# Gate weights loaded once and spread to the partitions by TensorE; the second set's analysis moved behind the first set's norm

## What was changed

- Each gate weight is loaded once, onto 96 partitions (three kinds of detail times 32). The softmax over three outputs needs only differences: outputs 0 and 1 less output 2. GpSimd forms them for the two coarse levels, VectorE for the fine one. TensorE spreads them to the four images by products with `copies`, four unit matrices side by side, 32 rows deep; ScalarE copies the result from PSUM to SBUF. The fine level is spread in two parts, by output. There are two dots a level in place of three, and none is split into parts any more.
- The second set's analysis stands behind the first set's norm, and its images are loaded later. Its half-way results go to `rec[0]` and no longer to `lh`.
- All four weight folds come before the first turn. The second set's logits are summed after group 0's first time step, and its exponential (with two table loads) stands in front of group 0's soft plus.
- In `gains` the sum over the outputs is taken by multiplications with an accumulator, with the level's factor in them.
- The second set's last merge is VectorE's again (`merge` on GpSimd is gone).

```diff
-        WD = [(wd_buf[:, 0:4608], 4, 128), (wd_buf[:, 4608:5760], 2, 64), (wd_buf[:, 5760:6048], 1, 32)]
-        wa_sb = wd_buf[:, 6048:6080]
+        LEVEL = [(4, 128), (2, 64), (1, 32)]
+        FINE, MID, COARSE = (r * c for r, c in LEVEL)
+        SMALL = 2 * (MID + COARSE)
+        KINDS = 3 * RB
...
+        half = (lh[:, :], rec[0])
...
-        def load_detail(queue, l, src, b):
-            queue.dma_start(WD[l][0][b * RB:(b + 1) * RB, :].rearrange("p (k n) -> p k n", k=3),
-                            src.rearrange("(k g n) o -> g k (n o)", k=3, g=RB)).then_inc(wd_loaded[l], 16)
-        def load_fine(queue, k, b):
-            n = 3 * WD[0][1] * WD[0][2]
-            queue.dma_start(WD[0][0][b * RB:(b + 1) * RB, k * n:(k + 1) * n],
-                            wd3.rearrange("(k g n) o -> g k (n o)", k=3, g=RB)[:, k]).then_inc(fine_loaded[k], 16)
+        def load_detail(queue, l, src):
+            n = 3 * LEVEL[l][0] * LEVEL[l][1]
+            queue.dma_start(raw[:, raw_at[l]:raw_at[l] + n],
+                            src.rearrange("(q n) o -> q (n o)", q=KINDS)).then_inc(wd_loaded[l], 16)
+        def difference_views(l):
+            n = LEVEL[l][0] * LEVEL[l][1]
+            w = raw[:, raw_at[l]:raw_at[l] + 3 * n].rearrange("p (n o) -> p o n", o=3)
+            return diff[:, diff_at[l]:diff_at[l] + 2 * n].rearrange("p (o n) -> p o n", o=2), w
         @block.sync
         def _(sp):
             sp.dma_start(img[:, 0:1024], x[0, :, 0:1024]).then_inc(x_loaded0, 16)
             sp.dma_start(img[:, 1024:2048], x[0, :, 1024:2048]).then_inc(x_loaded0b, 16)
-            sp.dma_start(img[:, 2048:3072], x[1, :, 0:1024]).then_inc(x_loaded1, 16)
-            sp.dma_start(img[:, 3072:4096], x[1, :, 1024:2048]).then_inc(x_loaded1b, 16)
-            for b in range(IMG):
-                load_detail(sp, 1, wd2, b)
-            sp.dma_start(par[:, :], params[:, :]).then_inc(par_loaded, 16)
-            for k in range(3):
-                for b in (0, 1):
-                    load_fine(sp, k, b)
+            load_detail(sp, 0, wd3)
...
             for c in range(2):
                 sp.dma_start(wbc[:, c * INNER:(c + 1) * INNER],
                              w_x[c * STATE:(c + 1) * STATE, :]).then_inc(wbc_loaded, 16)
+            sp.dma_start(img[:, 2048:3072], x[1, :, 0:1024]).then_inc(x_loaded1, 16)
+            sp.dma_start(img[:, 3072:4096], x[1, :, 1024:2048]).then_inc(x_loaded1b, 16)
...
+            def differences(l):
+                pool.wait_ge(wd_loaded[l], 16)
+                to, w = difference_views(l)
+                pool.tensor_tensor(out=to, in0=w[:, 0:2], in1=w[:, 2:3].broadcast_to(to.shape), op=SUB)\
+                    .then_inc(diff_ready, 1)
+            differences(2)
+            differences(1)
             deviations(0)
             gate_inputs(0, 0, MT)
-            merge()
             deviations(1)
...
+            def spread_small():
+                pe.wait_ge(copies_ready, 1)
+                pe.wait_ge(diff_ready, 2)
+                for k in range(3):
+                    q = slice(k * RB, (k + 1) * RB)
+                    nc.tensor.matmul(bank(5 + k)[:, 0:SMALL], lhsT=copies[q, :], rhs=diff[q, 2 * FINE:],
+                                     start=True, stop=True)
+                pe.wait_ge(wa_loaded, 16)
+                nc.tensor.matmul(bank(5)[:, SMALL:SMALL + COARSE], lhsT=copies[0:RB, :], rhs=wa_raw,
+                                 start=True, stop=True).then_inc(small_spread, 1)
+            def spread_fine(o):
+                pe.wait_ge(fine_diff_ready, 1)
+                if o:
+                    pe.wait_ge(small_ready, 2)
+                for k in range(3):
+                    q = slice(k * RB, (k + 1) * RB)
+                    last = nc.tensor.matmul(bank(3 * o + k), lhsT=copies[q, :],
+                                            rhs=diff[q, o * FINE:(o + 1) * FINE], start=True, stop=True)
+                last.then_inc(fine_spread, 1)
...
                 time_step(g, 0)
+                if g == 0:
+                    gate_logits(2, 0, 4)
...
+            spread_small()
+            spread_fine(0)
+            spread_fine(1)
             gate_logits(0, 0, 3)
             gate_logits(1, 3, 4)
-            for it in range(3):
+            pe.wait_ge(fine_ready, 2)
+            for it in range(MT):
                 fold_weights(it)
             pe.wait_ge(fold_ready, 2)
             turn(0, (0, 1))
             pe.wait_ge(fold_ready, 3)
             turn(1, (2, 5))
-            fold_weights(3)
             pe.wait_ge(win_loaded, 16)
             pe.wait_ge(xnT_ready, 4)
             project(0, 0, 0)
             project(0, 0, 1)
             fold_means()
-            gate_logits(2, 0, 4)
...
                     silu_x(g + 1)
+                    nc.scalar.preload_act_table_set("natural_log_exp_and_others")
+                    gate_functions(2, 0, 4)
...
-            for b in range(IMG):
-                act.dma_start(wa_sb[b * RB:(b + 1) * RB, :], wa.rearrange("(g n) o -> g (n o)", g=RB))\
-                   .then_inc(wa_loaded, 16)
-            for b in range(IMG):
-                load_detail(act, 2, wd1, b)
-            for k in range(3):
-                for b in (2, 3):
-                    load_fine(act, k, b)
+            load_detail(act, 2, wd1)
+            load_detail(act, 1, wd2)
+            act.dma_start(wa_raw, wa.rearrange("(g n) o -> g (n o)", g=RB)).then_inc(wa_loaded, 16)
+            act.dma_start(par[:, :], params[:, :]).then_inc(par_loaded, 16)
             nc.scalar.preload_act_table_set("natural_log_exp_and_others")
-            act.wait_ge(par_loaded, 16)
-            act.wait_ge(consts_ready, 1)
+            act.wait_ge(small_spread, 1)
+            A(small_view, ps[:, 5 * BANK:].rearrange("p (k n) -> p k n", k=3)[:, :, 0:SMALL], ACT.Copy)\
+                .then_inc(small_ready, 1)
+            A(wa_sb, bank(5)[:, SMALL:SMALL + COARSE], ACT.Copy).then_inc(small_ready, 1)
+            for o in range(2):
+                act.wait_ge(fine_spread, o + 1)
+                A(w_fine[:, 3 * o * FINE:3 * (o + 1) * FINE], ps[:, 3 * o * BANK:3 * (o + 1) * BANK], ACT.Copy)\
+                    .then_inc(fine_ready, 1)
             gate_functions(0, 0, 3)
             gate_functions(1, 3, 4)
...
+            take_fold(3)
             take_turned(0, (0, 1))
             take_turned(1, (2, 5))
-            take_fold(3)
             last_tap(0, 0)
             last_tap(0, 1)
             act.wait_ge(fold_summed, MT + 1)
             A(gw[:, :], bank(DZ[0])[:, 0:P * MT], ACT.Copy).then_inc(fold_ready, 1)
-            gate_functions(2, 0, 4)
...
+                dve.wait_ge(ident_ready, 1)
+                for k in range(3):
+                    q = slice(k * RB, (k + 1) * RB)
+                    last = V.tensor_scalar(copies[q, :].rearrange("p (b n) -> p b n", b=IMG),
+                                           ident[q, q].unsqueeze(1).broadcast_to([RB, IMG, RB]), 1.0, None, MUL)
+                last.then_inc(copies_ready, 1)
...
-                        step(V.tensor_tensor(lh[:, a:b], v[:, 0, a:b], v[:, 1, a:b], ADD))
-                        last = step(V.tensor_tensor(lh[:, n + a:n + b], v[:, 0, a:b], v[:, 1, a:b], SUB))
+                        step(V.tensor_tensor(half[s][:, a:b], v[:, 0, a:b], v[:, 1, a:b], ADD))
+                        last = step(V.tensor_tensor(half[s][:, n + a:n + b], v[:, 0, a:b], v[:, 1, a:b], SUB))
...
+                    if s == 0 and l == 0:
+                        dve.wait_ge(wd_loaded[0], 16)
+                        to, w = difference_views(0)
+                        V.tensor_tensor(to, w[:, 0:2], w[:, 2:3].broadcast_to(to.shape), SUB)\
+                            .then_inc(fine_diff_ready, 1)
...
-            def dot(s, l, o, final=0, part=None):
-                w, rows, cols = WD[min(l, 2)]
+            def dot(s, l, o, final=0):
+                rows, cols = LEVEL[min(l, 2)]
                 n = rows * cols
-                if part is not None:
-                    dve.wait_ge(fine_loaded[part], IMG * 16)
-                elif s == 0 and o == 0:
-                    dve.wait_ge(wd_loaded[l] if l < 3 else wa_loaded, IMG * 16)
+                if s == 0 and l:
+                    dve.wait_ge(small_ready, 2)
+                elif s == 0:
+                    dve.wait_ge(fine_ready, o + 1)
                 at = 3 + 3 * (2 - l) + o if l < 3 else 0
                 if len(wasted[s]) > 1:
                     dve.wait_ge(*wasted[s][-2])
                 waste = (lh[:, :], rec[1])[s].bitcast(bf16)[:, 2048 * (len(wasted[s]) % 2):]
-                if l < 3:
-                    c, wo, m = C[s][l][:, n:4 * n], w.rearrange("p (n o) -> p o n", o=3)[:, o], 3 * n
+                if l == 3:
+                    c, wo, to = C[s][2][:, 0:n], wa_sb, waste[:, 0:n]
                 else:
-                    c, wo, m = C[s][2][:, 0:n], wa_sb, n
-                if part is not None:
```

(104 more changed lines are left out.)

## The computation

```python
img = x[..., 0]                               # (8, 256, 256)
cur = img
for _ in range(3):                            # Haar analysis, three levels
    cur, h, v, d = _dwt2(cur)                 # sums and differences of neighbours, each way
    details.append((h, v, d))
aw = sigmoid(cur.reshape(B, -1) @ Wa + ba)
rec = cur * aw[:, :, None]
for (h, v, d), (Wd, bd) in zip(reversed(details), det_params):
    flat = jnp.stack([h, v, d], axis=1).reshape(B, -1)
    w = softmax(flat @ Wd + bd, axis=-1)      # Wd: (3 * n, 3): three outputs
    rec = _idwt2(rec, h * w[:, 0], v * w[:, 1], d * w[:, 2])
h = rec
h = h + mamba_like(layernorm(h), W_in, conv_w, conv_b, W_x, W_dt, b_dt, A_log, D, W_out)
h = h + ffn(layernorm(h), w1, b1, w2, b2)     # quantised to 127 levels, gelu between
```

## The kernel as it stood

| what | value |
|---|---|
| median of 3 runs | 273.91 us (273.12 to 275.35) |
| the profiled execution's own time | 273.91 us |
| its span in the trace | 272.1 us |
| VectorE (DVE) busy | 239.5 us, 88% |
| TensorE (PE) busy | 216.4 us, 80% |
| ScalarE (ACT) busy | 148.1 us, 54% |
| GpSimd (POOL) busy | 54.9 us, 20% |
| chain that ended last, by engine | PE 50%, DVE 36%, issue 6%, ACT 4% |

### Its profile

The page is one execution under the profiler, slowest core; times in us unless marked ns, Lnnn a source line. Parts: engine busy times, 40 slices in busy tenths (PEclk is TensorE's granted clock), DMA queues, the critical chain, the costliest instruction groups (busy, mean ns, idle before and its releaser), DMA issues.

```text
span 272.1 us, 2461 instructions
## 1 busy us (share of the span) xinstructions
PE 216.4 (80%) x738; PEld 116.3 (43%) x740; DVE 239.5 (88%) x488; ACT 148.1 (54%) x157; POOL 54.9 (20%) x49
## 2 busy tenths in 40 slices
PE   0000497998999999999999989999999639925984
PEld 0000343544444445444444434457888514303662
DVE  4999999999979999659796689999969988998994
ACT  0100002736455599469743699999201449977930
POOL 1000003000046510770331000000020300007991
PEclk9999999999999999999999999999999989985998
DMA  7999990000030001100010100300000000000233
GB/s 230 257 225 257 377 302 0 0 4 0 0 77 0 0 1 39 41 0 1 0 39 0 39 0 2 77 0 0 1 2 0 0 1 0 2 0 1 77 116 119
DMA packets 8350, 15.56 MB, mean 57 GB/s; under 512 B 1648, under 2 KB 3952, under 8 KB 8336
## 3 DMA queue, kind: packets, MB, share of 16 engines
q1 hardware_dynamic: 7408, 14.05, 17.6%
q10 hardware_dynamic: 928, 1.34, 2.4%
HBM read 11.20 MB, written 2.10 MB: 49 GB/s over the span
## 4 chain that ended last, share of the span: by engine, by line
PE 50%; DVE 36%; issue 6%; ACT 4%; DMA 1%; POOL 1%; DVEq 0%; ACTq 0%; POOLq 0%
PE ps L456 24%; PE ps L446 16%; PE ps L474 6%; DVE small L1245 6%; DVE arena L942 3%; DVE small L1003 2%; DVE lh L942 2%; DVE img L1260 2%; DVE wave L1268 2%; PE ps L638 2%; DVE arena L1044 2%; DVE lh L911 1%; DMA img<-in_x 1%; POOL small L349 1%; DVE wave L917 1%
## 5 line engine op out<-in xcount | busy, mean ns | idle before, releaser
L446 PE MATMUL ps<-xnT,winT 128*128 128x512 f32 x128 | 57.2, 595 | 1.3 <-DVE arena L1044 1.3
L456 PE MATMUL ps<-arena,fold 128*128 128x512 f32 x128 | 56.3, 593 | 0.9 <-ACT arena L722 0.9
L1044 DVE SCALAR_TENSOR_TENSOR arena<-ps,par,arena 128x510 f32<-128x510 f32 (+2 forms) x48 | 35.2, 744 | 10.3 <-ACT arena L695 9.1
L456 PEld LDWEIGHTS ps<-arena,fold 128*128 128x128 f32 x128 | 24.2, 190 | 31.4 <-issue 29.7
L446 PEld LDWEIGHTS ps<-xnT,winT 128*128 128x128 f32 x128 | 24.0, 190 | 31.1 <-issue 27.5
L349 POOL TENSOR_TENSOR small<-small 128x4 f32<-128x4 f32 x8 | 8.9, 1112 | 113.7 <-DVE small L1011 113.7
L474 PE MATMUL ps<-woutT,wave 128*128 128x256 f32 x128 | 28.0, 379 | 0.0
L421 PE MATMUL ps<-small,ones_blk 128*128 128x3 f32 (+2 forms) x10 | 2.4, 340 | 30.3 <-DVE lh L942 30.3
L474 PEld LDWEIGHTS ps<-woutT,wave 128*128 128x128 f32 x128 | 24.3, 190 | 4.2 <-issue 1.0
L360 POOL TENSOR_TENSOR arena<-arena,gates 128x512 f32<-128x512 f32 x10 | 13.3, 1361 | 52.8 <-DMA gates<-gate_row 31.8
L1083 DVE TENSOR_TENSOR_SCAN arena<-arena 128x256 f32<-128x256 f32 x32 | 19.9, 675 | 2.0 <-ACT arena L744 1.7
(11 more groups left out here) (122 smaller groups left out, 345.1 us busy)
## 6 DMA issues: line engine op xcount, KB each, us to landing
img<-in_x SPq DMA_DIRECT2D x4, 512.0 KB, 5.6
w_raw<-in_w_t SPq DMA_DIRECT2D x2, 1024.0 KB, 14.4
gates<-gate_row SPq DMA_DIRECT2D x16, 128.0 KB, 2.3
out<-img SPq DMA_DIRECT2D x7, 256.0 KB, 2.1
wave<-in_wd ACTq DMA_DIRECT2D x6, 192.0 KB, 12.2
wave<-in_wd SPq DMA_DIRECT2D x6, 192.0 KB, 13.4
arena<-in_w_x SPq DMA_DIRECT2D x1, 1024.0 KB, 19.1
arena<-in_w_dt_t SPq DMA_DIRECT2D x1, 1024.0 KB, 21.3
```

The source lines that it names most:

```text
L446: last = nc.tensor.matmul(bank(X0 + m % 2 if part == 0 else DZ[m]), lhsT=winT[:, c:c + P], rhs=xnT[:, k * NTOK + g * GRP:k * NTOK + (g + 1 ...
L456: last = nc.tensor.matmul(out, lhsT=w[:, k * stride + at:k * stride + at + P], rhs=xcv[g % 2][:, k * GRP:(k + 1) * GRP], start=k == 0, sto ...
L1044: ins = V.scalar_tensor_tensor(dst[:, :, j:], src[:, :, 0:SIDE - j], w, dst[:, :, j:], MUL, ADD)
```

## A guess before measuring

VectorE bounds the kernel up to the first norm, TensorE soon after. Head start 6.4 us plus convolutions 2.3 us make 8.7 us, less 1.2 us for VectorE's lateness: 266.4 us, 8 in 10 between 263.2 and 270.6.

## On the chip

Faster: a run takes 2.9% less time than it did.

The changed kernel took 267.20 us (median of 4 runs, 265.66 to 267.66) against 274.63 us (273.12 to 275.63) for the kernel before: ratio 0.9712, 95% interval 0.9679 to 0.9744. The profiled execution took 267.66 us, its span is 265.5 us (272.1 before). It was the slowest of the four: it lies 6.25 us under the profiled execution of the kernel before (273.91 us), where the medians lie 7.4 us apart.

The account below looks back on a forecast made before the run.

Parts of the forecast that it names:

- The main mechanism: Ahead of the first norm: the second set's analysis moves behind it, so TensorE's continuous stretch can begin earlier.
- 6.4 us of head start: Before the first norm: the first set's synthesis on VectorE starts 6.4 us earlier, last dot and gains over at 24.5.
- 2.3 us from convolutions in one piece: Behind the first norm: the convolution runs without gate arithmetic between, which gains another 2.3 us.
- 1.2 us of VectorE's lateness: At group 2: VectorE's merge makes the second norm and first recurrence about 2.5 us later against TensorE; 1.2 us taken off.
- The claim that the end is set by VectorE up to the first norm and by TensorE after it: Whole kernel: VectorE sets the end up to the first set's norm, TensorE soon after, almost without idle time from 61.92 us.
- the three spreads of each output: Before the first set's dots: three TensorE products per output that spread the fine weights, put at 2.7 to 5 us.
- 3.5 us from the second weights to the end of the gates: Before the synthesis: second fine weights ready about 21 us, last dot and gains over at 24.5.
- the fine difference: At the start of the added gate weight chain: VectorE's difference of the fine weights, put at about 1.2 us.
- the folds would end just when the norm does and cost nothing: TensorE before the first turn: folds wait for the last dot, end near 40.6 with the norm, and should cost nothing.
- The way to the other side: Half-clock spreads, hand-overs and late folds eat the head start, second norm stalls TensorE: 275.5 us; slower by over 1%: 0.06.
- a late second norm that stalls TensorE: Behind the first norm, in the adverse case: the later second norm stalls TensorE by 4 us.

## Looking back

### Why the prediction was right

The forecast was 266.4 us; 267.2 was measured, a gain of 7.4 us where 7.5 was forecast. The main mechanism was right, but so close a hit is luck. The sum was 6.4 us of head start, 2.3 us from convolutions in one piece, less 1.2 us of VectorE's lateness. By the two traces the head start at TensorE was 9.1 us, 2.8 us of it were lost at once to a lower clock, the convolutions gave 2.0 us and the lateness took 2.0: 6.3 us. The two large errors cancelled (2.7 us too little head start, 2.8 us for a clock that the sum did not have), and the two small ones (0.3 and 0.8 us) did not. The last 1.1 us of the measured gain are the difference between the profiled executions (6.25 us apart) and the medians, and no trace shows where they arise.

**The main cause** is that the first norm, ahead of which TensorE cannot start its long stretch, ended 9.1 us earlier, because 7.3 us of VectorE work for the second set (its analysis) no longer stood in front of it. With that analysis alone put back, TensorE's first turn came 7.8 us later and the kernel took 274.18 us, 0.4% under the kernel before (ratio 0.9965), where the whole change is 2.9% under it (0.9712). The analysis is not free where it now stands, though. With the old gate weights (loaded four times, three dots a level) in the new order the kernel took 277.55 us, 1.1% slower than before. The two halves need each other (time over that of the kernel before):

| | analysis ahead of the first norm | analysis behind it |
|---|---|---|
| old weights and dots | 1.0000 | 1.0111 |
| new weights and dots | 0.9965 | 0.9712 |

The upper left cell is the kernel before. It differs from the other three also in the place of the folds, the logits and the second set's dots, in the sum of `gains` and in the merge on GpSimd. What these are worth alone was not tried.

**The claim that the end is set by VectorE up to the first norm and by TensorE after it** was right for the sum but too simple. Behind the norm TensorE has few waits only as long as VectorE delivers each convolution and the second norm in time. Doing the second set's dots twice, 4.3 us of VectorE with the head untouched, gave the whole gain back: 274.77 us. So most of what the new weights and shorter dots are worth lies there. In front of the norm they bring less. With the analysis put back the synthesis began at 29.45 us against 30.88 in the kernel before, since dots and gates took 4.8 us less but began 3.3 us later. With the analysis behind the norm it began at 22.09 us with the new weights and at 23.66 with the old; the first turn was 3.8 us apart (37.93 and 41.72), because with the old weights the folds also began 3.2 us later and held the turn back. The change shortens a queue that its own move makes longer.

**The head start up to the synthesis** was put at 6.4 us and was 8.8. The last dot and the gates were forecast to end at 24.5 us and ended at 22.1. Two terms were too dear. The forecast took 2.7 to 5 us for the three spreads of each output; all six together took 3.79. They did run at the lower clock level, 1056 ns a record, but the three of an output, which use different rows, started together and took the time of one. And the forecast left 3.5 us from the second weights to the end of the gates; that took 2.5 us (19.55 to 22.09), 1.68 of it the dot, over weights that lie one behind the other. Two terms were too cheap or missing: the fine difference took 1.5 us, not 1.2, and the second half of the first images reached VectorE at 8.08 us (7.44 to 7.57 in the other runs with the new weights) in place of 6.08. The sum left that out; the new loads are the likely reason, which was not tried alone.

**That the folds would end just when the norm does and cost nothing** was half right. They ended 0.44 us before it, with little to spare: their first four records ran at the lower clock level, and with the old gate weights, where they began 3.2 us later and took 16.90 us in place of 15.68, they held the first turn back by 2.2 us. But the fourth fold had filled the time in which ScalarE empties the turned tokens. Without it TensorE was idle for 3.29 us, its granted clock fell to 0.50, and the first projection took 6.42 us in place of 3.60. With 3.4 us of products whose result nobody reads put into that gap the clock stayed at 1.00, the projection took 3.67 us and the kernel 264.44 us. This was the step that failed: the forecast counted the fold as work that only changed its place, and not what its absence does to the clock. The Trainium skill, TensorE: Matmul & The Clock Gate, Part 1, says that the throttled clock is the default and that activity releases it; the trace agrees, with 0.50 behind the gap, 1.00 with the gap filled, and the kernel's first products at the lower level until 25.2 us.

**The 2.3 us from convolutions without gate work between them** came in as 2.0: TensorE's head start over the kernel before was 6.3 us behind the slow projection and 8.3 at group 0's gate product.

**The 1.2 us taken off for VectorE's lateness at group 2** are the sum of the two waits there (0.97 and 0.23 us), but the lead shrank by 2.0 us over that stretch. With one of VectorE's maxima over the feed-forward weights (2.2 us) moved behind the convolutions in question both waits were gone, that stretch became 1.8 us shorter and the kernel took 264.50 us.

**The way to the other side** was that half-clock spreads, hand-overs and late folds eat up the head start. The spreads did run at half clock (1056 ns a record, as the 1061 ns at a granted clock of 0.50), but all six took only 3.79 us, because three ran at once, and the head start came. Its second part, a late second norm that stalls TensorE, is real, and came in both kernels with 4 us or more added to VectorE behind the first norm (old weights, dots done twice): a wait of 2.73 us for ScalarE, whose part of the norm stands in its queue behind a soft plus that waits for VectorE's first recurrence.

### What to carry to other kernels

Work for a second batch that stands in front of the first batch's critical result is worth moving behind it, but it lands in another queue: add up that engine's load in the new place. Here the move paid only together with shorter dots there. Work on TensorE that only filled a gap kept its clock up here, so before moving such work look at what the gap then does to the next products. Where a profile's clock column reads full from the start, hold the length of one product against that of the same product later: here the column hid that the first products ran at half clock. Where an engine's queue is full, look at which of its operations will stand beside another engine's, and not only at their number.

### What the runs showed of the hardware that was not expected

- Full-size products behind a gap of 3.2 to 3.3 us on TensorE started at a granted clock of 0.50 in the changed kernel. The eight records took 6.42 us, 6.20 with the second set's dots done twice, and 5.37 in three other kernels with the same gap (analysis put back, old weights, moved maximum), against 3.60 to 3.67 us without it. The clock rose again sooner in those three; why is open. A shorter gap can be enough: with the dots done twice the eight records behind one of 2.36 us took 5.40 us, while with the old weights the clock stayed at 1.00 behind one of 2.22 us.
- The first products of every kernel ran at the lower level, though the profile's clock column shows 1.00 there: 1056 to 1061 ns a record until 25.2 us in the changed kernel and until 38.0 us in the kernel before, 592 ns behind that. So the two earlier gaps of 3.3 us in the changed kernel (before 13.64 and before 21.4 us) say nothing on whether such a gap lowers the clock: it had not yet risen.
- Dots on VectorE with both inputs in SBUF took 1.61 us in place of 0.55 while GpSimd multiplied tiles in SBUF. In the changed kernel GpSimd's same work (71.43 to 76.39) fell on convolutions out of PSUM and on maxima over one input, which kept their 0.75 and 2.27 us, and on one subtraction of 12 columns that took 0.60 us in place of 0.17. In the kernel before it fell on the second set's synthesis, where two operations, the first of them with only one tile as input, took 1.52 and 1.75 us in place of 0.49 and 0.75. The Trainium skill, SBUF — State Buffer, Who interferes with whom, says that a VectorE instruction with two SBUF inputs contends with a GpSimd instruction that reads SBUF; the trace agrees for the dots. So the order of the changed kernel had a second merit that nobody had counted, about 1.6 us of VectorE (2.0 less 0.4, an estimate).
- Three products with 32 rows each, on different rows, took the time of one: their records started together, and the six products with 512 columns took 3.79 us at the lower clock level. Six products with 128 rows would take about 10 us there, an estimate from their 0.85 us from record to record, two records each.
- A dot over 1536 elements took 1.68 us from start to start with the weights in one piece and 2.2 us with them three elements apart, in the same place of the same order. The two kernels differ in more than that, and the step alone was not tried.
